# Selecting matrix of an edge-max kernel: one compare over 4 x 42 columns becomes four tensor-scalar compares over 64

### Which function is being tuned?

```python
h = relu(layernorm(x))                                   # [6250, 128]
feat = concat([h[dst], h[src] - h[dst]], axis=-1)        # [100000, 256]
messages = relu(feat @ W1 + b1) @ W2 + b2                # [100000, 128]
out = x + segment_max(messages, dst, 6250)               # 0 where a node has no edge
```

### What was edited?

`L` is laid out with 64 columns for each tile instead of 42. Instead of one tensor-tensor compare over the four tiles (128 partitions x 168 elements, both operands broadcast), each tile gets a tensor-scalar compare of the row 1..64 with one number per partition, four instructions a group, and the last of them signals. The matmul takes the first 42 columns of each tile as before. The counting row is made with 64 entries, of which an earlier use reads 42.

```diff
+    WL = 64
-        iota_free_i = sb("iota_free_i", [P, WN], i32)
-        iota_free1 = sb("iota_free1", [P, WN], f32)
+        iota_free_i = sb("iota_free_i", [P, WL], i32)
+        iota_free1 = sb("iota_free1", [P, WL], f32)
-        L = sb("L", [P, 2, GT, WN], f32)
+        L = sb("L", [P, 2, GT, WL], f32)
-            pool.iota(iota_free_i[:, :], pattern=[[1, WN]], base=1, channel_multiplier=0).then_inc(S_["pool_init"], 1)
+            pool.iota(iota_free_i[:, :], pattern=[[1, WL]], base=1, channel_multiplier=0).then_inc(S_["pool_init"], 1)
-                    i = pe.matmul(sel_ps[g % 2][0:WN, 0:F + 1], L[:, g % 2, t, :], ST[:, g % 2, t, :],
+                    i = pe.matmul(sel_ps[g % 2][0:WN, 0:F + 1], L[:, g % 2, t, 0:WN], ST[:, g % 2, t, :],
-            dve.tensor_scalar(thirds[:, :], iota_free1[:, :], 3.0, iota_part[:, 0:1], ALU.mult, ALU.is_le).then_inc(S_["dve_init"], 1)
+            dve.tensor_scalar(thirds[:, :], iota_free1[:, 0:WN], 3.0, iota_part[:, 0:1], ALU.mult, ALU.is_le).then_inc(S_["dve_init"], 1)
                 wait(dve, "sel_done", g - 1)
-                dve.tensor_tensor(L[:, g % 2, :, :],
-                                  iota_free1[:, :].rearrange("p (o w) -> p o w", o=1).to_broadcast([P, GT, WN]),
-                                  rel_last_col[:, r, m:m + GT].rearrange("p (t o) -> p t o", o=1).to_broadcast([P, GT, WN]),
-                                  ALU.is_equal).then_inc(S_["L_done"], 1)
+                for t in range(GT):
+                    i = dve.tensor_scalar(L[:, g % 2, t, :], iota_free1[:, :], rel_last_col[:, r, m + t:m + t + 1], None, ALU.is_equal)
+                i.then_inc(S_["L_done"], 1)
```

### What did one profiled run look like?

How to read it: one execution, slowest core, us unless ns; L and a number is a source line. 1 busy time by engine, 2 the same in 40 slices (tenths; PEclk the granted TensorE clock), 3 DMA queues, 4 the chain that set the end, 5 groups by cost and what they waited for, 6 DMA issues and landing times.

```text
span 1058.6 us, 17712 instructions
## 1 busy us (share of the span) xinstructions
PE 833.0 (79%) x4770; PEld 546.8 (52%) x4770; DVE 509.8 (48%) x1173; ACT 288.2 (27%) x464; POOL 771.0 (73%) x816
## 2 busy tenths in 40 slices
PE   2652588888888888888888788877877888887886
PEld 2651355555555555555555455444545555554554
DVE  3742255555545555555444445444444544454453
ACT  2532122222222222222222222222222222222222
POOL 2567777777777777777777777777777777777773
PEclk9965799999999999999999999999999999999999
DMA  7357644445444444444444444444444444444431
GB/s 171 113 171 231 183 129 129 128 130 130 130 125 126 129 128 130 129 129 129 127 120 117 120 118 125 124 117 121 119 118 116 127 117 125 116 124 117 122 88 36
DMA packets 109173, 134.49 MB, mean 127 GB/s; under 512 B 50265, under 2 KB 67491, under 8 KB 108885
## 3 DMA queue, kind: packets, MB, share of 16 engines
q1 hardware_dynamic: 72686, 77.29, 25.9%
q0 software_dynamic: 25024, 51.30, 17.9%
q10 hardware_dynamic: 11364, 4.76, 1.7%
HBM read 120.63 MB, written 15.82 MB: 129 GB/s over the span
## 4 chain that ended last, share of the span: by engine, by line
POOL 34%; PE 21%; DMA 16%; issue 15%; ACT 9%; ACTq 3%; DVE 2%; SPq 1%; POOLq 0%; DVEq 0%
POOL G L295 34%; PE bank L542 10%; PE bank L562 8%; DMA out_dram<-res 7%; ACT ST L461 4%; DMA G<-q_table,idx_all 4%; ACT H L455 3%; DMA p_planes<-p_part 2%; DMA p_win<-p_planes 2%; DMA w_sb<-in_L_gnn_W_dram 1%; ACTq L468 1%; ACTq L465 1%; PE bank L548 1%; PE bank L504 1%; PE bank L497 1%
## 5 line engine op out<-in xcount | busy, mean ns | idle before, releaser
L295 POOL DMA_INDIRECT G<-q_table,idx_all x782 | 749.9, 959 | 248.6 <-issue 242.5
L696 DVE TENSOR_TENSOR_SCAN S<-rowbuf,S,bank 128x512 f32<-128x512 bf16 x195 | 249.6, 1280 | 461.2 <-PE bank L548 461.2
L562 PEld LDWEIGHTS bank<-ST,L 128*42 128x42 f32 x1568 | 160.6, 117 | 242.0 <-ACT ST L461 242.0
L455 ACT ACTIVATE H<-bank,b_col 128x512 f32<-128x512 f32 x196 | 134.7, 687 | 524.1 <-PE bank L542 521.9
L562 PE MATMUL bank<-ST,L 128*42 128x129 f32 x1568 | 212.1, 277 | 78.9 <-ACT ST L461 78.9
L542 PE MATMUL bank<-ident,G 128*128 128x128 f32 x1564 | 231.0, 292 | 47.4 <-DMA G<-q_table,idx_all 46.9
L548 PE MATMUL bank<-H,w_sb 128*128 128x512 f32 x392 | 223.4, 652 | 23.9 <-ACT H L455 0.8
L542 PEld LDWEIGHTS bank<-ident,G 128*128 128x128 f32 x1564 | 193.6, 194 | 90.2 <-DMA G<-q_table,idx_all 65.4
L461 ACT ACTIVATE ST<-bank 128x512 f32<-128x512 f32 x196 | 117.0, 597 | 185.1 <-DMA out_dram<-res 165.8
L554 PE MATMUL bank<-ident,S 128*128 128x128 f32 x784 | 120.5, 277 | 0.1
L548 PEld LDWEIGHTS bank<-H,w_sb 128*128 128x128 f32 x392 | 60.4, 192 | 99.0 <-ACT H L455 97.3
(11 more groups left out here) (62 smaller groups left out, 133.1 us busy)
## 6 DMA issues: line engine op xcount, KB each, us to landing
rowbuf<-rows_dram SPq DMA_DIRECT2D x196, 256.0 KB
G<-q_table,idx_all POOLq DMA_INDIRECT x782
p_win<-p_planes SPq DMA_DIRECT2D x196, 31.5 KB
out_dram<-res ACTq DMA_DIRECT2D x196, 21.0 KB
x_win<-in_x_dram SPq DMA_DIRECT2D x195, 21.0 KB
p_planes<-p_part SPq DMA_DIRECT2D x12, 336.0 KB
out_dram<-in_x_dram SPq DMA_DIRECT2D x1, 3125.0 KB, 12.6
q_table<-q_rows SPq DMA_DIRECT2D x12, 224.0 KB
```

The lines of the kernel that those rows point to most:

```text
L295: pool.indirect_dma_start(G[:, c, t, :], None, q_table[:, :], bass.IndirectOffsetOnAxis(ap=idx_all[:, j // MT, j % MT:j % MT + 1], axis=0) ...
L455: act.activation(H[:, g % 2, :], A_ps[g % 2][:, :], ACT.Relu, bias=b1_col[:, :]).then_inc(S_["h_done"], 1)
L562: i = pe.matmul(sel_ps[g % 2][0:WN, 0:F + 1], L[:, g % 2, t, :], ST[:, g % 2, t, :], start=(t == 0), stop=(t == GT - 1))
L696: dve.tensor_tensor_scan(S[:, k, :], rowbuf[:, g % AHEAD, 1, :], M_ps[k][:, :], initial, ALU.add, ALU.max).then_inc(S_["scan_done"], 1)
```

### How long did it take before?

| | before |
|---|---|
| time, median of 3 | 1060.33 us |
| profiled execution, its own time / span | 1060.45 / 1058.6 us |
| PE busy | 833.0 us (79%) |
| GpSimd (POOL) busy | 771.0 us (73%) |
| VectorE (DVE) busy | 509.8 us (48%) |
| gathers, POOL L295 | x782, 749.9 us busy, mean 959 ns, 248.6 us idle before them |
| scan, DVE L696 | x195, mean 1280 ns, 461.2 us idle before it |
| L, DVE L685 | x196, 62.4 us busy, mean 318 ns |
| one-hot, DVE L679 | x196, 66.4 us busy, mean 339 ns |
| t_win, DVE L703 | x196, 67.3 us busy, mean 343 ns |
| res, DVE L707 | x196, 55.4 us busy, mean 283 ns |
| matmul with L, PE L562 | x1568, 212.1 us busy, mean 277 ns |
| chain that ended last, by engine | POOL 34%, PE 21%, DMA 16%, issue 15%, ACT 9% |

### What was predicted before the run?

The prediction took GpSimd, issuing 782 gathers one after another, to bound the loop over groups. From 1060.3 us it took off 6 for L's delays and added 3 for new collisions: 1057 us, range 1049 to 1071.

### What happened to the run time?

Change in run time: +0.61%.

The changed kernel took 1067.19 us (median of 5 runs, 1064.86 to 1070.21), against 1060.33 us before: a ratio of 1.0061, 95% interval 1.0034 to 1.0087, or 6.9 us more. The profiled execution took 1070.21 us.

A forecast was written before the change was run, and what follows sets the result against it.

The forecast's parts named there:

- Step 1: Loop over groups: GpSimd's 782 gathers set the end; VectorE's four instructions, 0.2 to 0.5 us more a group, stay hidden.
- Step 2: Gathers in the loop: 11.7 us above their median floor, of which meetings with VectorE's L instruction cause 5 to 7 us.
- The gather that it was read from: A gather begun 0.02 us before L took 1.16 us, 0.22 more, late by about what was left of L.
- Step 3: L in each group: four short pieces with gaps let gathers in sooner, saving 6 us and giving 2 to 4 back.
- a sign that this kind of instruction always yields: One-hot varies from 326 to 565 ns, L only 316 to 327: a tensor-scalar seems to wait for GpSimd.
- four in a row as one stretch: Four L pieces block GpSimd for 0.6 us instead of 0.32: about 15 us more, 1075 us; any slower end 0.28.

### Why the forecast of a faster kernel was wrong

**The main cause.** The end of this kernel comes when GpSimd has issued its 782 gathers, and the change made them longer: 756.7 us in the profiled execution instead of 749.9, or 6.8 us more, where the time grew by 6.9 us (1060.3 to 1067.2 us, ratio 1.0061, interval 1.0034 to 1.0087). Of the 6.8 us, 4.7 are gathers held up by VectorE's instructions; the rest is about 3 ns on every gather of that execution, which is not put down to the change (see "Open"). The four 64-column tensor-scalar instructions in a row held 67 gathers, 8.5 us in all, in a part of the gather where the single tensor-tensor instruction had delayed none; each of the 67 ended within 3 ns of the end of the fourth instruction. The gathers that began beside L, or beside res just ahead of it, lost 4.8 us instead of 10.1, and meetings with other instructions cost 3.3 us instead of 1.9. Three kernels show that it is this meeting: with the counting row read from PSUM, the same four instructions took longer (267 ns in the mean instead of 249) and the kernel 1053.7 us, so it needs the read from SBUF; with two of the four ahead of the res instruction and two behind it, 1056.4 us, so it needs the four in a row; with 42 columns each on the same layout, 1054.9 us, so it needs the width. At 80 columns the kernel took 1071.6 us.

**Step 1, the gathers' list sets the end, and VectorE's extra work is hidden: right.** The idle time ahead of the scan took up the longer work, 461.2 to 382.8 us; the four instructions took 0.73 us together, within the 0.5 to 0.8 estimated. In every kernel run the time followed the gathers' sum, not VectorE's: 741.7 us of gathers in the fastest (PSUM, where L costs VectorE 165.4 us), 760.6 in the slowest. From the first gather to the end, the traces of the other kernels differ from that of the kernel before by as much as their gathers' sums do, to within 0.3 us.

**Step 2, the excess of the gathers above their floor comes from meeting VectorE, L's share 5 to 7 of 11.7 us: right in kind, but the share was too small.** Gathers that began while L, or res just ahead of it, was running lost 10.1 us before. The gather that it was read from lost 0.22 us, said to be about what was left of L; L had 0.34 us left, and in all 63 such gathers the loss was what L had left less 0.11 to 0.13 us. That the layout had no part was taken for granted, and held: with the wider layout and the old instruction the kernel took 1060.0 us.

**Step 3, four short instructions with gaps let a gather in sooner, which saves L's 6 us and costs only 2 to 4 in new collisions: this step failed.** Meetings with L cost 10.1 us before and 13.3 after (4.8 beside the gather's start, 8.5 later in it): 3.2 us more where the sum had 3 less. The step looked only at the gather's start, where the one delayed gather of the profile stood, and took the gap between two instructions for an opening whatever their width. A gather meets this kind of instruction a second time, later. If the first of the row began 0.20 to 0.35 us after the gather's start, the gather lost 85 ns in the mean; from 0.35 to 0.515 us, 182 ns, up to 293. The four instructions beside them were longer by only 5 and 13 ns in sum, and the gathers ended with the fourth: GpSimd did not get in between them. At 42 columns the same meetings cost the gather 0 and 15 ns, and the row 127 and 64. There the step would have held: about 5 us faster. The one-hot, at most 565 ns where 328 is its median, had shown the second meeting in the profile before: a tensor-scalar that began 0.50 us into a gather waited for it, and took 0.56 us.

```profile
604.85 0.94 POOL L295 DMA_INDIRECT G<-q_table,idx_all  x1 [0.30 <-issue]
...
605.35 0.56 DVE L679 TENSOR_SCALAR onehot<-rowbuf,iota_win 126x512 bf16<-126x512 bf16 x1
```

It was read as a sign that this kind of instruction always yields. At 64 columns the row yielded only where it began later: from 0.515 to 0.70 us after the gather's start it was longer by 113 ns in the mean, and the gather by 9.

**The rival that the forecast named, four in a row as one stretch, 15 us more, was the right one for 64 columns.** Its price was too high. It had L hold twice as many gathers, each twice as long; L, or res just ahead of it, held 125 gathers instead of 63, twice as many, but for 106 ns in the mean instead of 160. At the gather's start it became cheaper: 4.8 us instead of 10.1.

The Trainium skill, "SBUF — State Buffer", section "SBUF: two separate sides", says that VectorE and GpSimd share one pair of SBUF ports under an exclusive lock, that a VectorE instruction in a 2-port mode holds the pair for its whole length, and that one with two SBUF inputs contends only with GpSimd work that reads SBUF. The traces agree as far as they go; which mode an instruction ran in they do not show. In the kernel before, the tensor-tensor began 0.49 to 0.735 us into 58 gathers and never took more than 320 ns, where the one-hot, a tensor-scalar from SBUF, waited in the same part of a gather, up to 565 ns; the four from PSUM neither waited nor made a gather wait. A lock that is held for one instruction would let GpSimd in between two; at 42 columns it got in, at 64 and 80 the held gathers ended within 4 ns of the end of the row.

**Open.** Why 42 columns let GpSimd in and 64 do not: the starts of two instructions of the row are 151 ns apart at 42, 163 at 64 and 171 at 80, and the trace does not show the moment of the hand-over. Where between 42 and 64 it turns was not tried. And in the changed kernel's trace all gathers are about 3 ns longer (minimum 943 and median 947 ns instead of 940 and 944), which makes 782 x 3 ns = 2.3 us; no other trace has it, the one with 80 columns neither. The shortest of GpSimd's 24 tensor-scalar instructions in the set-up, ahead of all gathers, took 786 ns in that execution and 782 in each of the seven other traces, so this seems to be of the execution and not of the change. The other four executions of the changed kernel, 1064.9 to 1067.2 us, have no trace that would show what made up their time.

### What carries over to other kernels?

Where GpSimd's gathers set the end, price a VectorE instruction also by what it does to a gather, in each part of the gather, and look for the sign in the traces: a duration that varies on either engine. Several short tensor-scalar instructions from SBUF in a row can hold a gather to the end of the last of them, as those of 64 and 80 columns did; fewer columns, other instructions between them, or an operand in PSUM took the delay away here. A free engine can be given longer instructions, as reading from PSUM did, if that keeps it off what the busy one needs.

### What did the runs show of the hardware that was not expected?

- At equal count and order, the width of the instructions turned the loss into a gain: 42, 64 and 80 columns took 1054.9, 1067.2 and 1071.6 us, though one instruction grew only from 231 over 240 to 246 ns at the median.
- A tensor-scalar instruction of 64 columns took 240 ns from SBUF and 266 ns from PSUM at the median, and the kernel with the slower one was 13.5 us faster (1067.2 to 1053.7 us).
- A gather meets VectorE twice. Each of the 63 gathers that the tensor-tensor held at their start lost what was left of that instruction less 0.11 to 0.13 us. Begun 0.20 to 0.56 us into a gather, it delayed none of 86 and did not wait. A single tensor-scalar from SBUF, the one-hot, begun 0.20 to 0.49 us into a gather, delayed none of 67 either; begun from there to 0.735 us, it waited itself and took up to 565 ns.
- Four tensor-scalar instructions of 64 columns from SBUF, begun 0.20 to 0.515 us into a gather, held 67 gathers until the fourth had ended, to within 3 ns, though at 42 columns the gather got in.
